# Two attentions' row moments, the gate's operands and a shared-expert block in a two-layer tower

### What does this kernel compute?

```python
h = tok(x)                        # embedding rows plus a per-domain low-rank correction; h is [16, 128, 256]
h = h + attn0(layernorm(h))       # 16 heads of 64
h = h + ffn0(layernorm(h))        # shared expert + 2 of 8 routed experts
h = h + attn1(layernorm(h))       # 16 heads of 16, relative positions
h = h + ffn1(layernorm(h))        # 16 experts, each picks 64 tokens

def layernorm(x): return (x - mean(x)) / sqrt(var(x) + 1e-5)
def ffn0(t):                                          # t is [2048, 256]
    shared = gelu(t @ sw1 + sb1) @ sw2 + sb2
    probs = softmax(t @ gate_w + gate_b)              # 8 columns
    topk_p, topk_i = top_k(probs, 2)
    ... # each token through its two experts, weighted by topk_p
    return routed + shared
```

### What does the change do?

It has three parts. At the end of both attentions VectorE keeps the statistics of the even blocks; ScalarE takes the odd ones, with a copy and a square that each accumulate a sum along the row, after loading the square root's table by a dummy operation; VectorE then multiplies the odd means by 16. The gate's matmuls take the gate's 16 columns as the loaded operand and 512 tokens as the moving one, so that the logits come out in rows; ScalarE copies them to SBUF and TensorE transposes them back, block by block. In ffn0 the hidden half of the shared expert's chunk 1 is moved behind the table's matmuls on TensorE, its subtraction on VectorE goes into the steps 1 and 2 of the tile pipeline, and the softmax's exponentials go ahead of its Gelu on ScalarE. The hunks left out declare semaphores and buffers and repeat the VectorE part for attention 1.

```diff
@@ -661,6 +663,20 @@
                                        ACT.Identity, bias=bias[:, j // 4:j // 4 + 1]).then_inc(qk_copied, 1)
 
             run(act, unit)
+            act.activation(root[:], c["ident"][:, 0:1], ACT.Sqrt)
+
+            def moment(n, func, **more):
+                act.activation(prob[n % 2][:, 0:2, :].rearrange("p n c -> p (n c)"), h[:, n // 2 * 2 + 1, :], func,
+                               **more).then_inc(moments, 1)
+
+            for q in range(S // 2):
+                s = 2 * q + 1
+                act.wait_ge(out_added, 8 * PAIRS - 8 + q + 1)
+                wait(act, moments, 2 * q - 1)
+                moment(2 * q, ACT.Copy, scale=1.0 / (16 * F), accum_out=stats.mv[:, s, 0:1])
+                act.wait_ge(moments, 2 * q + 1)
+                moment(2 * q + 1, ACT.Square, bias=stats.mv[:, s, 0:1], scale=-1.0 / 16,
+                       accum_out=stats.mv[:, s, 1:2])
 
         @block.vector
         def _(dve):
...
@@ -685,8 +701,13 @@
             def rows_after(q, p):
                 if q >= 0:
                     dve.wait_ge(out_added, 8 * p - 8 + q + 1)
-                    for s in (2 * q, 2 * q + 1):
-                        stats.rows(dve, s)
+                    dve.bn_stats(stats.stats[:, 2 * q, :], h[:, 2 * q, :]).then_inc(even_taken, 1)
+                    if q >= 1:
+                        aggregate(q - 1)
+
+            def aggregate(q):
+                dve.wait_ge(even_taken, q + 1)
+                dve.bn_aggr(stats.mv[:, 2 * q, :], stats.stats[:, 2 * q, :])
 
             def unit(p, par, blk, project, project_vs, attend, finish):
                 if project:
...
@@ -744,6 +765,10 @@
 
             run(dve, unit)
             rows_after(S // 2 - 1, PAIRS)
+            aggregate(S // 2 - 1)
+            odd_means = stats.mv[:].rearrange("p (q two) m -> p q two m", two=2)[:, :, 1, 0]
+            dve.wait_ge(moments, S)
+            dve.tensor_single_scalar(odd_means, odd_means, 16.0, op=ALU.mult)
     sp.close()
 
 
...
@@ -965,18 +993,25 @@
 
         @block.tensor
         def _(pe):
-            def gate_logits(s):
-                if s == 0:
+            def gate_rows(cc):
+                toks = slice(cc * BANK, (cc + 1) * BANK)
+                if cc == 0:
                     pe.wait_ge(gate_lo_ok, 1)
-                pe.wait_ge(norm.lo_ok, s + 1)
-                toks = slice(s * P, (s + 1) * P)
-                both = p_gate[:, s * 2 * E0:(s + 1) * 2 * E0]
+                pe.wait_ge(norm.lo_ok, 4 * cc + 4)
+                wait(pe, gate_copied, cc - 1)
                 for k in range(K):
-                    pe.matmul(both, x_hi[:, k, toks], gate_cut[:, k, :], start=k == 0, stop=False,
+                    pe.matmul(p_rows[cc][0:2 * E0, :], gate_cut[:, k, :], x_hi[:, k, toks], start=k == 0, stop=False,
                               skip_group_check=True)
-                    mm = pe.matmul(both[:, 0:E0], x_lo[:, k, toks], gate_hi[:, k, :], start=False,
+                    mm = pe.matmul(p_rows[cc][0:E0, :], gate_hi[:, k, :], x_lo[:, k, toks], start=False,
                                    stop=k == K - 1, skip_group_check=True)
-                if s == S - 1:
+                mm.then_inc(gate_made, 1)
+
+            def turn_gate(cc):
+                pe.wait_ge(gate_copied, cc + 1)
+                for s in range(4 * cc, 4 * cc + 4):
+                    mm = pe.transpose(p_gate[:, s * 2 * E0:(s + 1) * 2 * E0], gate_t[:, s * P:(s + 1) * P],
+                                      c["ident"][0:2 * E0, 0:2 * E0])
+                if cc == CH - 1:
                     mm.then_inc(logits_made, 1)
 
             def hidden(cc, m):
...
@@ -1021,20 +1056,23 @@
                 mm.then_inc(table_made, 1)
 
             def beside(s):
-                if s >= 3:
-                    gate_logits(s - 3)
+                if s in (6, 10, 14):
+                    gate_rows((s - 6) // 4)
+                if s in (11, 15):
+                    turn_gate((s - 11) // 4)
 
             norm.tensor(pe, beside)
-            for s in range(S - 3, S):
-                gate_logits(s)
+            gate_rows(CH - 1)
+            for cc in range(2, CH):
+                turn_gate(cc)
             for m in range(K):
                 hidden(0, m)
             count_places()
             for b in range(2):
                 output(0, b)
+            make_table()
             for m in range(K):
                 hidden(1, m)
-            make_table()
 
             expert = {}
 
...
@@ -1099,22 +1137,30 @@
                 if s == 1:
                     act.wait_ge(gate_in, 16)
                     act.copy(gate_hi, gate[:]).then_inc(gate_hi_ok, 1)
+                if s in (8, 12):
+                    copy_gate((s - 8) // 4)
                 if s in (4, 7, 12):
                     cut((4, 7, 12).index(s))
 
+            def copy_gate(cc):
+                act.wait_ge(gate_made, cc + 1)
+                act.copy(gate_t[:, cc * BANK:(cc + 1) * BANK], p_rows[cc][0:2 * E0, :]).then_inc(gate_copied, 1)
+
             norm.scalar(act, beside)
+            for cc in range(2, CH):
+                copy_gate(cc)
             act.wait_ge(small_in, 80)
             act.copy(b2_hi[:], b2[:]).then_inc(b2_hi_ok, 1)
             for m in range(K):
                 gelu(0, m)
             for e in range(3, 5):
                 cut(e)
+            act.wait_ge(top_ok, 2)
+            act.activation(shifted[:], shifted[:], ACT.Exp).then_inc(exped, 1)
+            act.activation(weight[1][:], weight[1][:], ACT.Exp).then_inc(exped, 1)
             for m in range(K):
                 gelu(1, m)
             cut(5)
-            act.wait_ge(top_ok, 2)
-            act.activation(shifted[:], shifted[:], ACT.Exp).then_inc(exped, 1)
-            act.activation(weight[1][:], weight[1][:], ACT.Exp).then_inc(exped, 1)
 
             def cut_rows(t):
                 act.wait_ge(turned, t + 1)
...
@@ -1243,8 +1289,6 @@
             dve.tensor_scalar_add(expert_i[:], of_tile[:], 1.0).then_inc(expert_ok, 1)
             lanes(2)
             lanes(3)
-            for m in range(K):
-                cut_hid(1, m)
             dve.wait_ge(table_made, 1)
             chain(dve.tensor_copy(second[:], p_tab[:, 0:TABLE]))
             chain(dve.scalar_tensor_tensor(size[:], second[:], -1.0, second[:], ALU.mult, ALU.max))
...
@@ -1289,6 +1333,8 @@
                     .then_inc(y_ok, 1)
 
             def between(i):
+                if i in (1, 2):
+                    cut_hid(1, i - 1)
                 if i < NE - 5:
                     cut_w(5 + i)
                 if filler.get(i, ("",))[0] == "hidden":
...
@@ -1599,6 +1646,25 @@
                                    bias=bq_rr[:, u + 1:u + 2]).then_inc(work_free[n % 2], 1)
 
             steps(step)
+
+            def mean(q, n):
+                s = 2 * q + 1
+                act.wait_ge(out_added, 8 + q + 1)
+                wait(act, moments, n - 1)
+                act.activation(prob[n % 2][:, 0:2, :].rearrange("p n c -> p (n c)"), h[:, s, :], ACT.Copy,
+                               scale=1.0 / (16 * F), accum_out=stats.mv[:, s, 0:1]).then_inc(moments, 1)
+
+            def variance(q, n):
+                s = 2 * q + 1
+                act.wait_ge(moments, n)
+                act.activation(prob[n % 2][:, 0:2, :].rearrange("p n c -> p (n c)"), h[:, s, :], ACT.Square,
+                               bias=stats.mv[:, s, 0:1], scale=-1.0 / 16,
+                               accum_out=stats.mv[:, s, 1:2]).then_inc(moments, 1)
+
+            act.activation(prob[2][:, 0, 0:1], c["ident"][:, 0:1], ACT.Sqrt)
+            for q in range(S // 2):
+                mean(q, 2 * q)
+                variance(q, 2 * q + 1)
 
         @block.vector
         def _(dve):
```

More of the change, by code:

```diff
@@ L450, in build_attention0 @@
         ot_hi, ot_lo = lt.sb("ot_hi", [P, T], F32R), lt.sb("ot_lo", [P, T], F32R)
+        root = lt.sb("root", [P, 1])
         w_in = [sp.sem(f"w_in{i}") for i in range(2)]
@@ L465, in build_attention0 @@
         out_made, out_added = sp.sem("out_made"), sp.sem("out_added")
+        even_taken, moments = sp.sem("even_taken"), sp.sem("moments")
         block = ctx.enter_context(nc.Block())
@@ L812, in build_ffn0 @@
         p_gate, p_tab = p_t, p_y
+        p_rows = [p_y, p_hid[0], p_y, p_hid[1]]
         stats.open(sp)
@@ L816, in build_ffn0 @@
             norm = Norm(sp, c, h, stats.mv, x_hi, x_lo, False, p_out + [p_h, p_x], whole=True, room=el)
+            gate_t = el.sb("gate_t", [2 * E0, T])
         with ExitStack() as middle:
@@ L836, in build_ffn0 @@
         gate_hi_ok, gate_lo_ok = sp.sem("gate_hi_ok"), sp.sem("gate_lo_ok")
+        gate_made, gate_copied = sp.sem("gate_made"), sp.sem("gate_copied")
         logits_made, top_ok, exped = sp.sem("logits_made"), sp.sem("top_ok"), sp.sem("exped")
```

### Where does the old version spend its time?

The page is one execution under the profiler, slowest core; times in us unless marked ns, Lnnn a source line. Parts: engine busy times, 40 slices in busy tenths (PEclk is TensorE's granted clock), DMA queues, the critical chain, the costliest instruction groups (busy, mean ns, idle before and its releaser), DMA issues. The chain is left out here.

```text
span 1480.7 us, 26272 instructions
## 1 busy us (share of the span) xinstructions
PE 1331.4 (90%) x9072; PEld 1158.8 (78%) x9072; DVE 923.8 (62%) x1960; ACT 649.9 (44%) x1226; POOL 492.7 (33%) x423
## 2 busy tenths in 40 slices
PE   6899999999687994689999847999999999999996
PEld 5689999998576773478887736888888888888885
DVE  4657878888886555758777875454444444445442
ACT  2344444444243444334444343455454544455542
POOL 4300000000025663400000025666655666666653
PEclk9999999999877998599999968999999999999998
DMA  4000000000143225200000062555544444554432
GB/s 136 18 8 15 9 15 8 0 1 1 56 145 103 87 81 157 61 15 2 1 1 2 1 203 73 108 107 114 107 103 99 99 99 103 103 103 100 105 53 29
DMA packets 51479, 97.45 MB, mean 66 GB/s; under 512 B 8705, under 2 KB 35842, under 8 KB 48962
## 3 DMA queue, kind: packets, MB, share of 16 engines
q0 software_dynamic: 29088, 45.91, 16.4%
q1 hardware_dynamic: 22306, 50.42, 10.5%
HBM read 68.12 MB, written 28.18 MB: 65 GB/s over the span
## 5 line engine op out<-in xcount | busy, mean ns | idle before, releaser
L2019 POOL DMA_INDIRECT out<-f_y,f_slot_i x128 | 211.5, 1653 | 184.1 <-ACT f_y L2139 157.9
L2010 POOL DMA_INDIRECT f_rows<-xn_rows,f_slot_i x128 | 138.5, 1082 | 61.2 <-issue 34.7
L2179 DVE TENSOR_TENSOR f_hid<-f_p_value,f_silu 128x512 f32<-128x512 f32 x128 | 88.2, 689 | 99.1 <-PE f_p_value L71 99.1
L71 PE MATMUL f_p_y<-f_w_hi,f_hid_hi 128*128 128x256 f32 x512 | 149.5, 292 | 0.0
L2128 ACT CAST f_hid_hi<-f_hid 128x512 fp32r<-128x512 f32 x128 | 79.5, 621 | 154.3 <-DVE f_hid L2179 154.3
L71 PE MATMUL f_p_y<-f_w_lo,f_hid_hi 128*128 128x256 f32 x512 | 143.3, 280 | 0.0
L71 PE MATMUL f_p_y<-f_w_hi,f_hid_lo 128*128 128x256 f32 x512 | 143.2, 280 | 0.0
L2184 DVE TENSOR_TENSOR f_hid_lo<-f_hid,f_hid_hi 128x512 fp32r<-128x512 f32 x128 | 88.8, 694 | 69.9 <-ACT f_hid_hi L2128 67.2
L912 POOL MEMSET f_tri_f<- 128x128 f32 x1 | 0.2, 205 | 329.0 <-POOLq L119 329.0
L71 PEld LDWEIGHTS f_p_y<-f_w_hi,f_hid_hi 128*128 128x128 f32 x512 | 96.2, 188 | 4.3 <-ACT f_y L2139 1.6
L71 PEld LDWEIGHTS f_p_y<-f_w_hi,f_hid_lo 128*128 128x128 f32 x512 | 97.6, 191 | 0.0
(11 more groups left out here) (400 smaller groups left out, 4007.0 us busy)
## 6 DMA issues: line engine op xcount, KB each, us to landing
f_w<-in_f_w SPq DMA_DIRECT2D x16, 1024.0 KB, 5.3
f_w<-in_f_w SPq DMA_DIRECT2D x16, 512.0 KB, 5.2
f_w_raw<-in_f_w SPq DMA_DIRECT2D x9, 512.0 KB, 4.7
a_w_raw<-in_a_w SPq DMA_DIRECT2D x8, 256.0 KB, 2.6
xn_rows<-f0a_ln_xn SPq DMA_DIRECT2D x4, 512.0 KB, 6.2
f_x_hi<-y_rows SPq DMA_DIRECT2D x8, 256.0 KB, 5.3
f_x_lo<-y_rows SPq DMA_DIRECT2D x8, 256.0 KB, 6.0
xn_rows<-router_ln_xn SPq DMA_DIRECT2D x4, 512.0 KB, 3.1
```

The source lines that it names most:

```text
L71: mm = pe.matmul(out, lhs, rhs, start=first and n == 0, stop=last and n == len(pairs) - 1)
L2010: pool.indirect_dma_start(out=rows[cc][:, q, :], out_offset=None, in_=rows_d, in_offset=slots(e, HALF * cc + q)).then_inc(rows_in[cc], 16)
L2019: pool.indirect_dma_start(out=out_rows, out_offset=slots(e, b), in_=y[cc][:, q, :], in_offset=None, compute_op=ALU.add).then_inc(added[b], 16)
L2179: dve.tensor_tensor(hid[f % 2][:], p_value[f % 2][:], silu[f % 2][:], ALU.mult)\
```

### How fast was the old version?

| what | value |
|---|---|
| time, median of 3 runs | 1483.5 us (1482.21 to 1484.46) |
| the profiled execution's own time | 1482.41 us |
| its span in the trace | 1480.7 us |
| busy share of the span: TensorE, VectorE, ScalarE, GpSimd | 90%, 62%, 44%, 33% |
| granted TensorE clock, mean of the span | 0.95 |
| granted TensorE clock from 400 to 422 us (normalization and gate of ffn0) | 0.50 |
| granted TensorE clock from 446 to 462 us (first tiles of the pipeline) | 0.50 |
| ends of the statistics of attention 0 and of attention 1 | 398.30 us, 852.84 us |
| gate matmul, start to start, from 400 to 422 us | 0.21 us |
| matmul over 512 columns, start to start, at clock 0.50 and at full clock | 0.43 us, 0.23 us |
| Gelu of 128x512 on ScalarE | 0.69 us |

### What did the forecast say?

VectorE was taken to bound the attention tails, TensorE at half clock and then a VectorE chain the start of ffn0. 6.2 + 1.2 - 1.5, about 6 us off 1483.5, gave 1477.5 us, between 1473.5 and 1481.5.

### What happened to the run time?

Faster: a run takes 0.54% less time than it did.

The time after is 1476.64 us, the median of 6 runs (1476.17 to 1479.21). The kernel before took 1484.91 us (6 runs, 1482.21 to 1487.81) beside it. The ratio is 0.9946, with an interval of 0.9934 to 0.9958. The profiled execution took 1476.95 us at a span of 1475.2 us, against 1482.41 and 1480.7 before. The busy shares have hardly moved: TensorE 90%, VectorE 62%, ScalarE 45%, GpSimd 33%, and the mean granted clock is 0.952.

A forecast was written before the change was run, and what follows sets the result against it.

The forecast's parts named there:

- Attention tails: End of both attentions: sharing the moments and loading the table early wins 3.1 us per attention, 6.2 for both.
- Gate: ffn0's normalization, paced by 64 gate matmuls at half clock: sixteen of 512 columns win 1.2 us.
- Remainder: Shared expert's moved work in ffn0: lifted subtraction wins nothing; matmuls and Gelus before the first tile, early subtractions lose 1.5 us.

### Why the time came out near the prediction, and the steps that missed

The forecast was about 6 us off, 1477.5 us, and 1476.64 was measured, 8.3 below the kernel before by medians. The main cause is the two attention tails: with the odd blocks' moments on ScalarE and the square root's table loaded early they became 6.31 us shorter, where 6.2 were forecast. The gate step failed, and the term for the shared expert's chunk was mis-sized by as much the other way. That these two misses cancel is luck, and so, in part, is how near the time itself came: all of the first six runs had a granted clock of 0.952, and eight later runs of the same kernel had a median of 1482.5 us, beside 1489.41 for before.

**Attention tails: held.** I had said that the moments of the odd blocks on ScalarE bring both engines level, and that the square root's table load goes into idle time, for 3.1 us in each attention. The traces show 3.23 and 3.08 us from the first addition to the first normalized block, 6.31 together, which is more than the 5.5 us between the two profiled spans. The parts were sized right too. With only the table load moved, the time from the last addition to the first normalized block fell by 1.03 us in the first tail and by 1.04 in the second, which leaves about 2.1 for the moments in each. VectorE now takes 0.99 us per pair of blocks and ScalarE 1.03 per odd block, and ScalarE ends last by 0.7 us. With the tails alone both took 11.21 and 11.01 us, as in the full change. The time of that kernel, 0.9976 of before [0.996, 0.9992], shows somewhat less than the 0.9957 that 6.3 us would give. In its profiled execution the second expert layer, which it leaves untouched, took 2.5 us longer. At equal mean clock, 0.943 to 0.945, its seven runs had a median of 1482.2 us and the fourteen of before one of 1487.4, which is 5.2 less.

The Trainium skill, in "ScalarE: Activation LUTs", section "What ACT_TABLE_LOAD costs", puts a switch at about 2.66 us, 1.28 for the load and 1.38 for a drain. Here the load is 1.28 us too, but the gain from moving it was 1.03 us, so the measurement decides: before, the square root began 1.25 us behind the start of VectorE's preparation of the variances (399.44 to 400.69), where it now begins 0.22 us behind it (397.89 to 398.11), and no further 1.38 us came off.

**Gate: the step that failed.** I had said that the 64 small matmuls pace the normalization and that sixteen wide ones win 1.2 us. The first half is right. In the kernel before, TensorE needs 1.19 us per block, and holding GpSimd's subtractions out of the way left the stretch at 20.65 us. The second half is wrong: from the first normalized block to the logits it took 20.59 us, 0.06 less, and with the gate alone 20.65. The forecast let the normalization follow once TensorE was relieved and put nothing for three waits that the traces show in its place. VectorE's normalizations stall beside GpSimd's subtraction of a weight, 1.95 and 2.28 us instead of 0.40; before, TensorE's own pace hid such stalls. The wide matmuls wait for four blocks and come as lumps of 1.85 us ahead of the next transposes. And when the stalls were taken away, by holding GpSimd's subtractions back, the logits came only 0.43 us sooner, as ScalarE then waited 3.06 us for a weight on its way from memory. Only the stalls were taken away by a run; the shares of the lumps and of the weight are read from the timeline and not measured one by one. The new tail with its copy and transposes was not the reason: behind the last split VectorE waits 2.27 us for the logits and waited 2.38 before.

The Trainium skill describes such a collision in "SBUF — State Buffer", section "SBUF: two separate sides": VectorE and GpSimd share a pair of ports, and for certain VectorE instructions whichever engine starts first holds the pair for its whole instruction while the other waits. This trace agrees: both long normalizations start behind a subtraction of GpSimd and end 0.15 or 0.16 us after it, and with the subtractions held back each takes 0.40 us.

**What the forecast left out: TensorE's clock between the logits and the table.** In the profiled execution of before the clock was 1.00 from 428.4 to 440.4 us; after the change it was 0.50 from 425.7 to 445. The new gate looks like the cause. TensorE now does the shared expert's first hidden half at full clock and then stands idle for 2.24 us, where it waited 0.96 before; and with the gate alone the table came 2.0 us later, with the tails and the gate 1.5. But the runs do not show it to be the cause. Of six traces that keep the old gate, four also ran at 0.50 there, with waits between none and 1.37 us. One of them was the kernel before with nothing but GpSimd's subtractions held back, and its table came 2.7 us later, 0.7 of that from VectorE's steps beside the subtractions. What makes the clock fall in this stretch stays open.

**Remainder: priced too high, and one effect missed.** I had said that taking the subtractions from VectorE wins nothing ahead of the table, and that the matmuls and Gelus ahead of the first tile and the two early subtractions cost 1.5 us. The wait for the table did swallow the subtractions: it grew from 0.84 to 2.05 us and the table was read 23.14 us after the logits, 23.15 before. The cost was 0.54 us at the first tile (1.0 with this part alone), where ScalarE still has the Gelus and a cast ahead of the tile's split, and nothing in the early steps (10.03 us to the first output, 10.02 before). I missed that the move takes the hidden half out of the table's way when the clock is low. At half clock the table came 23.14 to 23.28 us after the logits in the five traces with the move and 23.52 to 25.86 in the four without it. So beside before's profiled execution, which had the full clock there, the small terms came to about +0.5 (gate -0.06, remainder +0.54) where I had them at +0.3; they were each wrong by about 1 us, in opposite directions.

**What stays open.** By the medians the gain is 8.3 us, by the profiled spans 5.5. The kernel before varies, from 1481.8 to 1494.2 us over all runs, and in 31 of them the time follows the mean granted clock, by 0.8 us per 0.001 of it (0.950 gave 1482.3 to 1482.6, 0.941 gave 1488.3 to 1491.0). In 19 later runs the slope is the same, but the times are some 3.7 us longer at the same clock, so only runs of the same rounds are compared. The profiled execution of before is at the fast end. The changed kernel had 0.952 in its first six runs, and 0.947 to 0.952 in the later eight, where it took 0.9955 of before [0.9939, 0.9971] and before had 0.940 to 0.949. Among these, six runs of the change and eight of before share clocks of 0.947 to 0.949; their medians are 1483.95 and 1487.4, so at equal clock the change is worth 3.5 us there. The rest of the difference between the medians goes with the clock, and why the 3.5 us are less than the tails' 6.3 us is not shown. Three traces with the whole change (one of them with GpSimd's subtractions held back) have the tiles done in 112.6 to 112.7 us from first to last output, all other kernels in 113.6 to 116.0. That the change itself holds the clock up in the later stages would fit, but no run tells it from the clock's own drift: the tails with the remainder gave 0.9942 [0.9923, 0.996], the tails with the gate 0.9964 [0.9951, 0.9978], and these intervals overlap with the full change's.

### What carries over to other kernels?

Look at the end of each stage for a chain on one engine while another idles: sharing such a tail between two engines and loading the next function's table inside it paid in full in the traces here, and the sum could be worked out from rows to a tenth of a microsecond. A cut in the pacing engine's work pays only as far as the next engine's waits let it, so list the waits that its pace now hides before pricing it. Matmuls that nothing waits for soon can be queued behind those that another engine waits for: here that cost 0.5 to 1.0 us at the first tile and kept the table from coming late at half clock. Before blaming a low clock on a change, look at the same stretch in several traces without it. Compare medians together with the granted clock, and read effects below half a per cent from stretches of the traces.

### What did the runs show of the hardware?

- A normalization of 128x256 on VectorE, 0.40 us by itself, took 1.95 and 2.28 us beside a GpSimd subtraction of 128x1024, and ended 0.15 or 0.16 us after it.
- An accumulated sum on ScalarE is a second instruction of 0.19 us behind the activation. A copy and a square that depends on its sum came to 1.03 us per block, against 0.89 for two that do not wait.
- TensorE's clock in one stretch, from 8 to 16 us behind the logits, was 1.00 in two traces and 0.50 to 0.52 in nine of nearly the same program. The wait just ahead of it, between none and 2.26 us, did not tell which. A matmul over 512 columns started every 0.43 us at the low clock and every 0.23 us at the high one.
- One core's time moved by 0.8 us for each 0.001 of mean granted clock, with the same program (31 runs at 0.940 to 0.950, and 19 later ones at 0.940 to 0.949).
